# Seven per-stage instruction orders in place of four, and parameters loaded first, in a fused two-layer sequence kernel

## The diff under test

Each engine gets seven lists in place of four. `filling` takes the second step of the start (a chunk in the prep place, none in the scan place), `second` takes the second `entry` step (chunk 1 in the scan place, chunk 0 in the tail place), and `ending` the last steps, in which neither the gate nor the prep place has a chunk. The order inside every list is new, in those of the middle (`step`) too. No operation is added or taken away, and no tile changes. Besides, `par` gets a semaphore of its own and is the only small input loaded ahead of the first block of x; `ffb` and `rows` are loaded behind the gate weights, and their users wait for them where they first read them. The diff is cut: the lists of ScalarE, those of `second`, `step` and `closing`, and parts of others are left out. They move the same calls about.

```diff
@@ -212,7 +212,8 @@
         block = ctx.enter_context(nc.Block())
 
 
-        def steps(opening, entry, step, closing):
+
+        def steps(opening, filling, entry, second, step, closing, ending):
             def chunk(i):
                 return CHUNKS[i] if 0 <= i < NCHUNK else None
 
@@ -220,11 +221,11 @@
                 ahead, gate, prep, scan, tail = (chunk(i - lag) for lag in LAGS)
                 part = step
                 if gate is None and i > 0:
-                    part = closing
+                    part = closing if prep is not None else ending
                 elif scan is None:
-                    part = opening
+                    part = opening if prep is None else filling
                 elif scan.i < ENTRY:
-                    part = entry
+                    part = entry if tail is None else second
                 part(ahead, gate, prep, scan, tail)
 
         def conv_done(eng, ch):
@@ -235,9 +236,7 @@
 
         @block.sync
         def _(sp):
-            for src, dst in ((par, par_sb), (ffb, ffb_sb)):
-                sp.dma_start(dst[:], src[:]).then_inc(S["small_loaded"], 16)
-            sp.dma_start(rows_sb[:], rows.rearrange("(o a) d -> o a d", o=1).to_broadcast([P, 3, D])).then_inc(S["small_loaded"], 16)
+            sp.dma_start(par_sb[:], par[:]).then_inc(S["par_loaded"], 16)
 
             x_blocks = x.rearrange("k o p b d -> k o (p b) d")
             out_blocks = out.rearrange("k o p b d -> k o (p b) d")
@@ -266,6 +265,8 @@
                     sp.dma_start(dst, src.rearrange("(h k) n -> k h n", k=P)).then_inc(weight_loaded[n], 16)
 
                 weight("gate", gate_w[:], gateT)
+                sp.dma_start(ffb_sb[:], ffb[:]).then_inc(S["small_loaded"], 16)
+                sp.dma_start(rows_sb[:], rows.rearrange("(o a) d -> o a d", o=1).to_broadcast([P, 3, D])).then_inc(S["small_loaded"], 16)
                 weight("out", out_w[:], outT)
                 weight("w1_0", w1[0][:], w1a)
                 weight("w2_0", w2[0][:], w2a)
@@ -287,7 +288,7 @@
                 if tail is not None:
                     store(tail)
 
-            steps(step, step, step, step)
...
@@ -304,7 +305,6 @@
                                     pattern=[[-1, P]], channel_multiplier=1).then_inc(S["ident_ready"], 1)
             pool.wait_ge(S["const_ready"], 2)
             pool.wait_ge(S["eps_ready"], 2)
-            pool.wait_ge(S["small_loaded"], 48)
 
             def gate_scales(ch):
                 c, nb, n = ch.i, ch.nb, LN_GATE
@@ -366,6 +366,8 @@
             def rms_residual(ch):
                 c = ch.i
                 pool.wait_ge(S["o_scaled"], BLOCKS[c + 1])
+                if c == 0:
+                    pool.wait_ge(S["small_loaded"], 32)
                 norm_w = rows_sb[:, 0, :].unsqueeze(1).to_broadcast([P, ch.nb, D])
                 nc.gpsimd.tensor_tensor(x1[:, 0:ch.nb, :], x1[:, 0:ch.nb, :], norm_w, ALU.mult).then_inc(S["o_weighed"], 1)
                 pool.wait_ge(S["o_weighed"], c + 1)
...
@@ -402,116 +404,116 @@
                 nc.gpsimd.tensor_copy(carry[:, n, :], hs[:, n % HRING, :, ch.T - 1]).then_inc(S["carry_saved"], 1)
 
             def opening(ahead, gate, prep, scan, tail):
-                if prep is not None:
-                    row_scales(LN_PREP, prep)
                 if gate is not None:
                     decay_steps(gate)
                     inv_rms(gate)
                     rms_residual(gate)
                     gate_scales(gate)
-                if ahead is not None:
-                    conv_add(ahead, 1)
-                if gate is not None:
                     add_bias(LN_GATE, 0, x1, x1b, S["x1b_ready"], gate)
-                if prep is not None:
-                    save_carry(prep, 0)
-                    save_carry(prep, 1)
-                    sum_states(prep, 1)
-                if ahead is not None:
-                    conv_add(ahead, 2)
-                if prep is not None:
-                    save_carry(prep, 2)
-                if ahead is not None:
-                    conv_add(ahead, 3)
-                if prep is not None:
-                    sum_states(prep, 2)
-                    save_carry(prep, 3)
-                    sum_states(prep, 3)
-                    save_carry(prep, 4)
+
+            def filling(ahead, gate, prep, scan, tail):
+                row_scales(LN_PREP, prep)
+                decay_steps(gate)
+                inv_rms(gate)
+                rms_residual(gate)
+                gate_scales(gate)
+                conv_add(ahead, 1)
+                add_bias(LN_GATE, 0, x1, x1b, S["x1b_ready"], gate)
+                save_carry(prep, 0)
+                conv_add(ahead, 2)
+                conv_add(ahead, 3)
+                save_carry(prep, 1)
+                sum_states(prep, 1)
+                save_carry(prep, 2)
+                sum_states(prep, 2)
+                save_carry(prep, 3)
+                sum_states(prep, 3)
+                save_carry(prep, 4)
 
             def entry(ahead, gate, prep, scan, tail):
-                if scan is not None:
-                    if scan.i > 0:
-                        save_carry(scan, 0)
-                if tail is not None:
-                    sum_states(tail, NS - 1)
-                if scan is not None:
-                    if scan.i > 0:
-                        save_carry(scan, 1)
-                if tail is not None:
-                    readout(tail, gate)
-                if prep is not None:
-                    row_scales(LN_PREP, prep)
-                if scan is not None:
-                    if scan.i > 0:
-                        sum_states(scan, 1)
-                if tail is not None:
-                    row_scales(LN_Y, tail)
...
-            def closing(ahead, gate, prep, scan, tail):
-                if scan is not None:
-                    save_carry(scan, 0)
-                if tail is not None:
...
+                if scan is not None:
                     sum_states(scan, 8)
-                if tail is not None:
-                    add_bias(LN_Y, 1, x3, x3b, S["x3b_ready"], tail)
-                if scan is not None:
                     save_carry(scan, 11)
                     sum_states(scan, 9)
                     save_carry(scan, 12)
                     sum_states(scan, 10)
                     sum_states(scan, 11)
                     sum_states(scan, 12)
+                if ahead is not None:
+                    conv_add(ahead, 2)
+                if scan is not None:
                     save_carry(scan, 13)
                 if tail is not None:
                     row_scales(LN_OUT, tail)
@@ -643,9 +586,78 @@
                     save_carry(scan, 14)
                     sum_states(scan, 13)
                     sum_states(scan, 14)
+                if ahead is not None:
+                    conv_add(ahead, 3)
+                if scan is not None:
                     save_carry(scan, 15)
 
...
+            def ending(ahead, gate, prep, scan, tail):
+                sum_states(tail, NS - 1)
+                readout(tail, gate)
+                if scan is not None:
+                    sum_states(scan, 1)
+                row_scales(LN_Y, tail)
+                if scan is not None:
+                    sum_states(scan, 2)
+                    sum_states(scan, 3)
+                    sum_states(scan, 4)
+                add_bias(LN_Y, 1, x3, x3b, S["x3b_ready"], tail)
+                if scan is not None:
+                    sum_states(scan, 5)
+                    sum_states(scan, 6)
+                    sum_states(scan, 7)
+                    sum_states(scan, 8)
+                    sum_states(scan, 9)
+                    sum_states(scan, 10)
+                    sum_states(scan, 11)
+                    sum_states(scan, 12)
+                    sum_states(scan, 13)
+                row_scales(LN_OUT, tail)
+                if scan is not None:
+                    sum_states(scan, 14)
+
+            steps(opening, filling, entry, second, step, closing, ending)
 
 
         @block.scalar
...
@@ -653,7 +665,7 @@
             def par_col(h, k):
                 return par_sb[:, h, k:k + 1]
 
-            act.wait_ge(S["small_loaded"], 48)
+            act.wait_ge(S["par_loaded"], 16)
             nc.scalar.mul(half_bias[:], par_sb[:, :, WR_B:WI_B + 1], 0.5).then_inc(S["hb_ready"], 1)
             nc.scalar.activation(A_neg[:], par_sb[:, :, A_LOG:A_LOG + NS], ACT.Exp).then_inc(S["A_exp"], 1)
             act.wait_ge(S["la_neg"], 1)
@@ -773,6 +785,8 @@
                 mm, done = ((S["up0_mm"], S["relu0"]), (S["up1_mm"], S["relu1"]))[layer]
                 if f == 0 and before is not None:
                     act.wait_ge((S["down1_mm"], S["down0_mm"])[layer], PAIRS[before.i + 1])
+                if ch.i == 0 and layer == 0 and f == 0:
+                    act.wait_ge(S["small_loaded"], 32)
                 act.wait_ge(mm, FB * ch.i + f + 1)
```

(241 more changed lines are left out.)

1534 lines of the change are left out of this document (793 added, 741 removed).

## What the kernel has to compute

```python
# layer 0, recurrence
x_conv = _causal_depthwise_conv(x, conv_weight, conv_bias)
r_t = jax.nn.sigmoid(x_conv @ Wr_w.T + Wr_b)
i_t = jax.nn.sigmoid(x_conv @ Wi_w.T + Wi_b)
a_t = jnp.power(a_base[None, None, :], 8.0 * r_t)
b_t = jnp.sqrt(jnp.clip(1.0 - a_t * a_t, 1e-06, None)) * (i_t * x_conv)
h = _parallel_scan(a_t, b_t)
return _rmsnorm(h @ out_w.T, norm_w)
...
# layer 1, state space
dt = jax.nn.softplus(ssm_params[..., -1:] * dt_proj_w[None, None, :, 0] + dt_proj_b)
dA = jnp.exp(dt[..., None] * A[None, None])
dBx = dt[..., None] * B_ssm[:, :, None, :] * x_conv[..., None]
def step(h, inp):
    h = dA_t * h + dBx_t
    y_t = jnp.einsum('bdn,bn->bd', h, C_t)
...
x = _layernorm(x + _L0_attn_ref(...), axis=-1)
x = _layernorm(x + _L0_ffn_ref(...), axis=-1)
x = _layernorm(x + _L1_attn_ref(...), axis=-1)
x = _layernorm(x + _L1_ffn_ref(...), axis=-1)
```

## The kernel as it stood

| | before |
|---|---|
| median of 3 | 956.32 us |
| lowest, highest | 954.75, 956.44 us |
| profiled execution | 953.83 us, its span 952.0 us |
| TensorE busy | 792.9 us (83%) |
| VectorE busy | 786.3 us (83%) |
| ScalarE busy | 673.2 us (71%) |
| GpSimd busy | 586.6 us (62%) |
| mean granted TensorE clock | 0.914 of full speed |

### One profiled run, no edit

The page is one execution under the profiler, slowest core; times in us unless marked ns, Lnnn a source line. Parts: engine busy times, 40 slices in busy tenths (PEclk is TensorE's granted clock), DMA queues, the critical chain, the costliest instruction groups (busy, mean ns, idle before and its releaser), DMA issues. The chain is left out here.

```text
span 952.0 us, 9608 instructions
## 1 busy us (share of the span) xinstructions
PE 792.9 (83%) x2802; PEld 530.0 (56%) x2802; DVE 786.3 (83%) x993; ACT 673.2 (71%) x1345; POOL 586.6 (62%) x488
## 2 busy tenths in 40 slices
PE   2285866988988899999999999998997797588685
PEld 2164643746565656475647564756475556356464
DVE  5425677486799999999999999999999999999750
ACT  4348687399768867997799779867976785474542
POOL 0203447448747786788678867886787577556431
PEclk9597977989998899999999999999999998799597
DMA  8100000000100010001000100010000000000000
GB/s 316 36 1 22 23 1 22 1 1 0 57 1 0 1 56 1 0 1 67 1 1 1 61 1 0 1 45 0 1 1 28 1 1 0 22 1 1 22 1 22
DMA packets 10340, 19.49 MB, mean 20 GB/s; under 512 B 1456, under 2 KB 5296, under 8 KB 10288
## 3 DMA queue, kind: packets, MB, share of 16 engines
q1 hardware_dynamic: 10288, 18.88, 5.9%
HBM read 14.69 MB, written 4.19 MB: 20 GB/s over the span
## 5 line engine op out<-in xcount | busy, mean ns | idle before, releaser
L384 POOL TENSOR_TENSOR y<-y,hC 128x1024 f32<-128x1024 f32 (+3 forms) x140 | 270.9, 1935 | 63.2 <-DVE hC L1475 58.9
L1916 PE MATMUL pC<-w,hT 128*128 128x256 f32 x1024 | 232.9, 382 | 4.4 <-ACT hT L777 4.3
L842 ACT ACTIVATE dA<-dt,A_neg 128x512 f32<-128x512 f32 (+3 forms) x320 | 185.6, 629 | 51.8 <-DVE hs L1464 51.6
L1916 PEld LDWEIGHTS pC<-w,hT 128*128 128x128 f32 x1024 | 193.5, 191 | 38.8 <-issue 6.3
L1464 DVE TENSOR_TENSOR_SCAN hs<-dA,carry,pS 128x512 f32<-128x512 f32 (+3 forms) x192 | 193.5, 1008 | 11.8 <-DVE pS L1449 4.0
L2039 PE MATMUL pS<-stack,sel 97*128 97x512 f32 (+3 forms) x320 | 151.7, 526 | 45.4 <-DVE hs L1464 45.3
L1449 DVE TENSOR_TENSOR pS<-u,pS 128x1024 f32<-128x1024 f32 (+3 forms) x160 | 159.6, 997 | 28.3 <-PE pS L2039 27.5
L1475 DVE TENSOR_TENSOR hC<-hs,pS 128x1024 f32<-128x1024 f32 (+3 forms) x160 | 158.0, 987 | 10.9 <-PE pS L2039 10.6
L1464 DVE TENSOR_TENSOR_SCAN hs<-dA,pS 128x512 f32<-128x512 f32 (+1 forms) x128 | 138.4, 1082 | 13.7 <-POOL carry L402 4.6
L777 ACT ACTIVATE hT<-pA,ffb_sb 128x512 f32<-128x512 f32 (+3 forms) x160 | 94.3, 597 | 64.0 <-PE pA L1909 63.7
L1909 PE MATMUL pA<-tg,w 128*128 128x512 f32 (+3 forms) x320 | 124.9, 538 | 5.2 <-ACT hT L777 4.8
(11 more groups left out here) (120 smaller groups left out, 1114.4 us busy)
## 6 DMA issues: line engine op xcount, KB each, us to landing
xt<-xT SPq DMA_DIRECT2D x6, 515.0 KB, 4.7
xtok<-x SPq DMA_DIRECT2D x6, 512.0 KB, 5.1
out<-x3b SPq DMA_DIRECT2D x6, 512.0 KB, 3.0
w<-w1a SPq DMA_DIRECT2D x1, 1024.0 KB, 8.3
w<-w2a SPq DMA_DIRECT2D x1, 1024.0 KB, 10.4
w<-w1b SPq DMA_DIRECT2D x1, 1024.0 KB, 8.3
w<-w2b SPq DMA_DIRECT2D x1, 1024.0 KB, 9.9
xt<-xT SPq DMA_DIRECT2D x2, 259.0 KB, 7.8
```

Source lines behind the costliest of these rows:

```text
L384: nc.gpsimd.tensor_tensor(y[:, :, 0:ch.T], so_far, hC[:, n % CRING, :, 0:ch.T], ALU.add).then_inc(S["y_sum"], 1)
L842: nc.scalar.activation(dA[:, k % ARING, 0:ch.T], dt[ch.side][:, h, 0:ch.T], ACT.Exp, scale=A_neg[:, h, n:n + 1]).then_inc(S["dA_ready"], 1)
L1916: mm = nc.tensor.matmul(dst[:, b * D:b * D + D], src(k, t0), w[:, k, :], start=k == 0, stop=k == nk - 1)
```

## Forecast, written ahead of the run

VectorE was taken to bound the middle, but at the start to wait for chains through other engines. From 956.3 us, 5.7 us of priced terms and 9.4 us of returned idle time gave 941 us, range 930 to 952.

## Measured

The edit hardly moved the run time (-0.45%).

| | before | changed |
|---|---|---|
| median (17 executions each, side by side) | 954.75 us | 950.44 us |
| lowest, highest | 950.77, 956.55 us | 947.14, 953.75 us |
| profiled execution, its span | 953.83, 952.0 us | 948.42, 946.6 us |

The changed kernel takes 0.9955 of the time before (95% interval 0.9939 to 0.9971), 4.3 us less. Of the changed kernel's 17 executions eight lie between 947.1 and 948.9 us (mean granted clock 0.919 to 0.926 of full speed) and eight between 952.0 and 953.8 us (0.912 to 0.918), so its median stands in the gap between two groups; whether the clock makes the groups or goes along with them is not shown. The profiled execution is of the lower group.

A forecast was written before the change was run, and what follows sets the result against it.

The forecast's parts named there:

- new lists for the start would give back a tenth of VectorE's 98.8 us of idle time there, 9.4 us: First 250 us: fitting `filling`, `entry` and `second` to their steps returns a tenth of 98.8 less 4.9 us idle, 9.4 us.
- The three priced terms: Earlier parameters 1.5 us, centring of w2 behind the recurrence 3.4 us, one sum at the end 0.8 us; together 5.7 us.
- The parameters and the centring, 1.5 + 3.4 = 4.9 us: Start: one small load ahead of x saves 1.5 us; chunk 0's log decays taken before w2's centring save 3.4 us.
- the first term: Start: ScalarE's first convolution, at 7.76 us, comes earlier with one small load ahead of x; estimated 1.5 us.
- That a lead at the start carries through the full middle: What the start gives back moves the whole saturated middle, 250 to 888 us, forward.
- That the reordered middle gives nothing: Middle, 250 to 888 us: only 27.3 us of VectorE are idle, so no gain was counted.
- The end, one sum of 0.8 us: End: one of three sums goes ahead of the last-but-one chunk's row scales, 2.46 / 3 = 0.8 us.
- The way to the other side that was named, 965 us: x1 transposes ahead of chunk 0's first B rows; middle's waits grow 14 us; 965 us. Slower by over 0.2%: 0.08.

## Afterwards

### Why the forecast of 941 us missed

**The main cause of the measured outcome.** The first list (the order of the first two steps, with the centring of w2 behind chunk 0's recurrence), together with the early parameters, gives about 7.7 us: with these two alone the kernel took 947.3 us against 955.0 (ratio 0.9916). The other six new lists give nothing on top and take 2 to 5 us of that back: the changed kernel gained 4.3 us, and 5.6 when it ran again on another chip (ratios 0.9955 and 0.9944), and with all of the change but the first list it took 959.0 us against 954.1, 4.9 us more (1.0041, 1.0025 to 1.0058). The early parameters are in both parts, but alone they change nothing that can be measured (0.9991); 0.9916 times 1.0041 over 0.9991 is 0.9966, inside the first interval of the changed kernel (0.9939 to 0.9971) and just above the second (0.9929 to 0.9959).

How the loss divides among the six is shown in part, and is not settled. The traces have it in the steps behind the start: from chunk 0's first state input on VectorE to chunk 2's, four traces with all new lists there took 169.5 to 170.1 us, and five with the old ones 166.9 to 168.3. That is about 2 us. 1.6 us of it are the time that one VectorE product took longer, 2.84 us in place of 1.20 in each trace with the new list of the third of these steps (`second`), where it meets a GpSimd addition (see the last section). But the changed kernel with the old lists put back in these three steps took 948.4 us against 955.1 (ratio 0.9943), no less than with the new ones.

**The step that failed: that new lists for the start would give back a tenth of VectorE's 98.8 us of idle time there, 9.4 us.** This was a share, not a row. Without the first list, the two steps from chunk 0's product to chunk 2's (the `u<-dt,v` that ends a chunk's preparation) took 171.5 us in place of 168.0 with VectorE's busy time unchanged: 3.5 us more of idle time where 9.4 us less had been counted. The loss is real but its size is rough: the kernel that has only the early parameters, with all lists old, took 169.3 us there, 1.3 more than the kernel before. Nor did the new second list (`filling`) bring VectorE further: behind the new first list, chunk 0's first state input stood at 84.0 to 84.9 us with it and at 84.0 to 84.9 us without it.

The traces show where the idle time stayed. In the changed kernel the entry list puts the decays of state 11 behind three relus on ScalarE, the relus wait for TensorE, and VectorE stood still for 7.9 us; the kernel before had those decays ahead of the copies of x1T. With the old entry list put back that wait was gone, 10.7 us of waits for decays fell to 2.7, but the waits for TensorE's rows rose from 7.2 to 14.2 us, and chunk 2's product came no earlier. So one wait stood in front of another: idle time on VectorE at the start was not free to take, since it belongs to chains through the other engines.

**Without that share the sum would have come close, by luck.** The three priced terms alone, 5.7 us, lie near the measured 4.3, but the 4.3 are made of 7.7 us less what the other lists took back. The sum also started from 956.3 us, the median of three executions, where 17 gave 954.75.

**The parameters and the centring, 1.5 + 3.4 = 4.9 us: the mechanism was right, the first term too small.** The centring's 3.4 us were right: chunk 0's log decays, ready at 17.06 us, had been taken at 20.48. The convolution's own advance had been an estimate and came out at 3.4 us in the profiled execution of the changed kernel, and at 2.6 to 3.0 in eight other traces with the same load order. Together the two moves had the log decays taken 6.8 us earlier there (20.48 to 13.64), and 6.0 to 6.3 in the six other traces that have the new first list too. But the first term has no worth of its own: the parameters alone gave 954.6 against 955.0 us, since the convolution ran 2.8 us earlier and VectorE then waited 4.4 us in place of 1.9 for the load of w2. Only when the centring left that place did the earlier convolution count. With the early parameters and the first list alone the profiled execution led by 6.6 us at chunk 0's product and by 5.9 at the end; the 7.7 us are the difference of the medians.

**That a lead at the start carries through the full middle was right.** With the first list and the parameters alone, 6.6 us at chunk 0's product were 6.2 at chunk 1's, 6.2 at chunk 2's and 5.9 at the end, through a middle where VectorE is busy for more than 95% of the time.

**That the reordered middle gives nothing was right; whether it costs something is open.** From chunk 2's to chunk 7's product the profiled executions took 471.0 us before and 472.4 after; with the first list and the old middle 470.6, with the new middle 470.4. In the changed kernel VectorE's idle time in that stretch fell from 16.4 to 14.6 us, and its busy time rose from 454.6 to 457.8 us, 1.6 us of it by the one product at its start; counted from behind that product the stretch is 469.1 us before and 469.5 after. With the old middle list put back, the changed kernel did take 947.0 us against 955.0 (ratio 0.9911, 0.9895 to 0.9928), less than with the new one. That the same list costs nothing behind the old lists of the start and some us behind the new ones is measured, but its trace shows 1.3 us of it at most, and some of the changed kernel's executions lie near 953 us without a trace of them. What differs in those stays open.

**The end, one sum of 0.8 us: right.** One of three sums did go ahead of the row scales. From the start of their `rstd` to that of the product `yg` behind the sums the time fell from 3.38 us (926.67 to 930.05) to 2.53 (922.09 to 924.62), so 0.85 us. The whole end, from chunk 9's product, fell by 1.6 us, from 70.2 to 68.7, but with the old lists it took 67.9 to 70.2 in four traces, so that is within what one sequence varies by.

**The way to the other side that was named, 965 us, did not come,** but one half of it did: with the transposes of x1 ahead of the first B rows, VectorE waited 3.6 us for its first state input; the product ahead of it, which had taken 2.8 us before, took 0.7 there, so 1.4 us of that wait were a loss. What it named for the middle, 14 us more of waits, is not there.

### What to carry to other kernels

Take a change of many orders apart list by list before believing in its sum: here one list, with the parameters, was worth 7.7 us, and the other six together cost 2 to 5. Idle time of the engine that is full elsewhere is only worth what its inputs' engines can deliver: ask of every moved instruction what stands ahead of it in the list of its producer, and what that waits for. Of two moves on one chain, ask which must be made before the other counts: here the earlier parameters were worth nothing until the centring had left its place. Removing the longest wait is not yet a gain: look which wait stands behind it.

### What the runs showed of the hardware

VectorE's busy time rose from 786.3 to 789.5 us with the same instructions. The product `u<-dt,v` of chunk 2 took 2.84 us in the changed kernel and 1.20 before. The timelines of the changed kernel, VectorE and then GpSimd:

```profile
250.62 2.84 DVE L1460 SCALAR_TENSOR_TENSOR u<-dt,v 128x1024 f32<-128x1024 f32 x1
```
```profile
250.02 2.36 POOL L347 TENSOR_TENSOR conv<-conv,yg 128x1024 f32<-128x1024 f32 x1
252.33 1.18 POOL L324 TENSOR_TENSOR ve<-row_ms,eps_rows 128x2 f32<-128x2 f32 x1
```

The product starts 0.6 us into GpSimd's addition and ends 1.1 us after it; then GpSimd's next one, on two columns, takes 1.18 us, where the same operation on three columns took 0.19 us at 921.8 us. In the kernel before no GpSimd operation was running when that product started. There it was chunk 0's product that met an addition, VectorE and GpSimd:

```profile
88.64 2.84 DVE L1437 SCALAR_TENSOR_TENSOR u<-dt,v 128x512 f32<-128x512 f32 x1 [1.50 <-ACT dt L829]
```
```profile
88.58 2.35 POOL L347 TENSOR_TENSOR conv<-conv,yg 128x1024 f32<-128x1024 f32 x1
```

In the changed kernel that addition starts 1.6 us behind chunk 0's product, and the product takes 0.69 us. So the new orders removed one such collision and made another.

The Trainium skill, "SBUF — State Buffer", section "SBUF: two separate sides", says that a VectorE operation with two inputs in SBUF and a GpSimd operation that reads SBUF take a shared pair of ports as an exclusive lock, so the later one blocks. The traces agree in both directions: 2.84 us in place of 1.20, and 2.84 in place of 0.69, for the product that came second, and 1.18 in place of 0.19 us for the GpSimd operation behind it. So a new order can cost busy time as well as waits, and a busy share can rise without more work. Over all ten chunks these products account for 0.8 of the 3.2 us more of busy time (12.2 to 13.0 us); that the rest is of this kind was not shown.
